# First attention: constant matmuls, weights loaded in pieces, score matmuls reordered; last stage: one rounding pass

## The diff under test

The 3 MB load of the last stage's weights becomes 12 loads of 256 KB, one in each of the batches 1 to 12 and behind the shifted rows of that batch; ScalarE sums each piece by itself in the batch after it, and the sums are combined one batch later than before. Ahead of batch 0 TensorE waits for the maxima of 14 units and then does 16 matmuls on constant data (`occupy`, 512 columns, 32-bit reduced); in the last batch of the first attention, where pass one has no more work, it does 2 at each of eight places. In each quarter the four pass-one matmuls that used array rows 0 to 63 and 64 to 127 change places: those of rows 64 to 127 now come right behind pass two of rows 0 to 63 and ahead of `weigh`, those of rows 0 to 63 behind pass two of rows 64 to 127. In the last stage `quantise` is one VectorE instruction that writes 32-bit values with the rounding constant still in them; the transposes take 32-bit data, and ScalarE takes the constant off when it evacuates them. The reciprocal is taken of the largest value itself.

```diff
@@ -28,6 +28,8 @@
 N_CONSTS = 5
+BIT_PIECES = 12
+BURST, LAST_FILL = 16, 2
 STAGE_COLS = 3072
@@ -114,11 +116,13 @@
     bit_f = sb("bit_f", [P, 3, 2 * FF])
-    bit_sum = sb("bit_sum", [P, 3])
-    bit_abs = sb("bit_abs", [P, 2 * FF], BF16)
+    bit_sum = sb("bit_sum", [P, BIT_PIECES])
+    bit_total = sb("bit_total", [P, 3])
+    bit_abs = sb("bit_abs", [P, FF // 2], BF16)
     bit_scale = sb("bit_scale", [P, 3])
...
     ones = sb("ones", [P, P])
+    filler = sb("filler", [P, 2 * D], F32R)
 
@@ -132,9 +136,10 @@
         shift_in p2_ready exp_done v_psum vst_done pv_done out_done factor_chain factor_done
-        fin_done act_set bit_in bit_mean bit_chain bit_scaled""".split()
+        fin_done act_set bit_mean bit_chain bit_scaled""".split()
     s = {n: sem(n) for n in names}
     x_in = [sem(f"x_in{i}") for i in range(4)]
+    bit_in = [sem(f"bit_in{i}") for i in range(2)]
     dist_in = [sem(f"dist_in{i}") for i in range(SLOTS)]
@@ -223,12 +228,13 @@
                     load_ctx(b + 3)
-                if b == 1:
-                    sp.dma_start(bit_f[:], shared["bit_dram"].rearrange("i p n -> p i n")).then_inc(s["bit_in"], 16)
                 if ready(b - 1):
...
                     shift(b + 1)
+                if 1 <= b <= BIT_PIECES:
+                    i, cols = (b - 1) // 4, slice((b - 1) % 4 * (FF // 2), ((b - 1) % 4 + 1) * (FF // 2))
+                    sp.dma_start(bit_f[:, i, cols], shared["bit_dram"][i, :, cols]).then_inc(bit_in[b % 2], 16)
                 if ready(b - 1):
@@ -255,7 +261,7 @@
             def pass1(n, unit):
-                g, pair = unit // 2, unit % 2
+                g, pair = unit // 2, 1 - unit % 2
                 if unit == 0:
@@ -303,33 +309,43 @@
             wait(pe, s["weights_in"], 64)
+            def occupy(pair, count):
+                for _ in range(count):
+                    nc.tensor.matmul(p1[pair][:, 0:2 * D], filler[:, 0:P], filler[:], start=True, stop=True)
+
             for b in range(-4, B + 1):
+                if b == 0:
+                    wait(pe, s["max_done"], 14)
+                    occupy(0, BURST)
                 for q in range(4):
...
                         pass2(b, 4 * q + 1)
+                    n, unit = (b + 1, 6) if q == 0 else (b + 2, 2 * q - 2)
+                    if ready(n):
+                        pass1(n, unit)
+                    elif b == B - 1:
+                        wait(pe, s["max_done"], 8 * B)
+                        occupy(0, LAST_FILL)
                     if q == 0 and ready(b - 1):
...
                         weigh(b, q - 1)
-                    n, unit = (b + 1, 6) if q == 0 else (b + 2, 2 * q - 2)
                     if ready(b):
                         pass2(b, 4 * q + 2)
-                    if ready(n):
-                        pass1(n, unit)
-                    if ready(b):
                         pass2(b, 4 * q + 3)
...
                         pass1(n, unit + 1)
+                    elif b == B - 1:
+                        occupy(1, LAST_FILL)
                     if q == 0 and ready(b + 3):
                         project_qk(b + 3)
-                    elif q == 0 and b == B - 3:
-                        wait(pe, s["act_set"], 4)
-                        wait(pe, s["dve_set"], 2)
+                    elif q == 0 and b == B - 2:
+                        wait(pe, s["act_set"], 1 + BIT_PIECES)
                         wait(pe, s["vst_done"], b + 1)
-                        nc.tensor.matmul(misc[:, 0:3], ones[:], bit_sum[:], start=True, stop=True).then_inc(s["bit_mean"], 1)
+                        nc.tensor.matmul(misc[:, 0:BIT_PIECES], ones[:], bit_sum[:], start=True, stop=True).then_inc(s["bit_mean"], 1)
                     elif q == 1 and ready(b + 1):
-                        if b == B - 3:
+                        if b == B - 2:
                             wait(pe, s["bit_chain"], 1)
@@ -387,9 +403,12 @@
                 dve.wait_ge(s["bit_mean"], 1)
-                nc.vector.tensor_scalar(shared["bit_mean"][:], misc[:, 0:3], 1.0 / (D * FF), Q_EPS,
+                nc.vector.tensor_reduce(bit_total[:], misc[:, 0:BIT_PIECES].rearrange("p (i k) -> p i k", i=3),
+                                        AX.X, ALU.add).then_inc(s["bit_chain"], 1)
+                dve.wait_ge(s["bit_chain"], 1)
+                nc.vector.tensor_scalar(shared["bit_mean"][:], bit_total[:], 1.0 / (D * FF), Q_EPS,
                                         ALU.mult, ALU.max).then_inc(s["bit_chain"], 1)
-                dve.wait_ge(s["bit_chain"], 1)
+                dve.wait_ge(s["bit_chain"], 2)
                 nc.vector.reciprocal(bit_scale[:], shared["bit_mean"][:]).then_inc(s["bit_chain"], 1)
@@ -404,14 +423,16 @@
                 if i == 2:
+                    wait(dve, s["bit_chain"], 3)
                     nc.vector.tensor_scalar(w, w, bit_scale[:, i:i + 1], ROUND, ALU.mult, ALU.add).then_inc(s["bit_scaled"], 1)
...
                 if i == 2:
-                    wait(dve, s["bit_chain"], 5)
+                    wait(dve, s["bit_chain"], 6)
                     nc.vector.tensor_scalar(shared["bit_w"][i][:], w, ROUND, None, ALU.subtract)
...
             nc.vector.memset(one_rows[:], 1.0).then_inc(s["dve_set"], 1)
+            nc.vector.memset(filler[:].bitcast(F32), 1.0)
             nc.vector.memset(ones[:], 1.0).then_inc(s["dve_set"], 1)
@@ -434,7 +455,7 @@
                         low_part(b + 3)
-                    if q == 0 and b == B - 3:
+                    if q == 0 and b == B - 2:
                         bit_scales()
@@ -474,19 +495,20 @@
 
-            def sum_bit_weights(i):
-                act.wait_ge(s["bit_in"], 16)
-                wait(act, s["act_set"], i + 1)
-                nc.scalar.activation(bit_abs[:], bit_f[:, i, :], ACT.Abs,
-                                     accum_out=bit_sum[:, i:i + 1]).then_inc(s["act_set"], 1)
+            def sum_bit_weights(k):
+                i, cols = k // 4, slice(k % 4 * (FF // 2), (k % 4 + 1) * (FF // 2))
+                wait(act, bit_in[(k + 1) % 2], half_of(k))
+                wait(act, s["act_set"], k + 1)
+                nc.scalar.activation(bit_abs[:], bit_f[:, i, cols], ACT.Abs,
+                                     accum_out=bit_sum[:, k:k + 1]).then_inc(s["act_set"], 1)
 
...
                 w = bit_f[:, i, :]
-                wait(act, s["bit_chain"], 2)
+                wait(act, s["bit_chain"], 3)
                 nc.scalar.activation(w, w, ACT.Identity, scale=bit_scale[:, i:i + 1], bias=magic[:, 0:1]).then_inc(s["bit_scaled"], 1)
...
             def place_bit_weights(i):
-                wait(act, s["bit_chain"], 3 + i)
+                wait(act, s["bit_chain"], 4 + i)
                 nc.scalar.activation(shared["bit_w"][i][:], bit_f[:, i, :], ACT.Identity, bias=magic[:, 1:2])
@@ -504,10 +526,10 @@
                             evacuate(b - 1)
+                        if k == 13 and 2 <= b < 2 + BIT_PIECES:
+                            sum_bit_weights(b - 2)
                     if q == 0 and ready(b + 3):
                         high_part(b + 3)
-                if 3 <= b < 6:
-                    sum_bit_weights(b - 3)
             for i in range(2):
@@ -1652,19 +1674,21 @@
     hqs = sb("hqs", [P, B])
-    hq = [sb(f"hq{i}", [P, FF], BF16) for i in range(2)]
+    hq = [sb(f"hq{i}", [P, FF]) for i in range(2)]
+    down_unit = sb("down_unit", [P, 1])
+    magic_neg = sb("magic_neg", [P, 1])
     hq_t = [sb(f"hq_t{i}", [P, FF], BF16) for i in range(2)]
...
     u_ps = ps("u", FF)
-    h_tr = ps("h_tr", FF, BF16)
+    h_tr = ps("h_tr", FF)
     x_tr = ps("x_tr", 2 * P, BF16)
...
     names = """set_done aggr sqrt_done x_chain square_done xq_done xq_steps rq_done w_chain xt_ready xt_read
-        g_ready u_ready silu_done h_done sq_done max_done ms_done pow_done h_chain hs_done hq_done
+        g_ready u_ready silu_done h_done sq_done max_done ms_done pow_done h_chain hq_done
         ht_ready ht_read y_ready x_done stored""".split()
@@ -1705,7 +1729,7 @@
                 for c in range(HCH):
-                    last = nc.tensor.transpose(h_tr[:, c * P:(c + 1) * P], hq[b.parity][:, c * P:(c + 1) * P], ident[:])
+                    last = nc.tensor.transpose(h_tr[:, c * P:(c + 1) * P], hq[b.parity][:, c * P:(c + 1) * P], ident_f[:])
                 last.then_inc(s["ht_ready"], 1)
@@ -1726,7 +1750,7 @@
 
-            pe.wait_ge(s["set_done"], 5)
+            pe.wait_ge(s["set_done"], 7)
             transpose_x(fixed(0))
@@ -1749,6 +1773,8 @@
             nc.vector.tensor_copy(ident[:], ident_f[:]).then_inc(s["set_done"], 1)
+            nc.vector.memset(magic_neg[:, 0:1], -ROUND).then_inc(s["set_done"], 1)
+            nc.vector.tensor_scalar(down_unit[:], wmean[:, 2:3], gates[:, 3:4], 1.0 / 127, ALU.mult, ALU.mult).then_inc(s["set_done"], 1)
             for b in range(B):
@@ -1796,6 +1822,7 @@
                 wait(dve, s["sq_done"], b.number - 1)
+                wait(dve, s["hq_done"], b.number - 1)
```

(19 more changed lines are left out.)

## What the kernel has to compute

```python
x = x + tanh(g_xattn[0]) * attn0(layernorm(x), ctx, mask)
x = x + tanh(g_ffn[0])   * mixture(layernorm(x))          # 8 experts, top 2, and a shared one
x = x + tanh(g_xattn[1]) * attn1(layernorm(x), ctx)       # 16 heads of 128, 4 key heads
x = x + tanh(g_ffn[1])   * bitlinear_ffn(layernorm(x))

def attn0(target, source, mask):        # 16 heads of 8 channels, 256 positions of 128 channels
    q, k, v = Wq @ target + bq, Wk @ source + bk, Wv @ source + bv
    dot = einsum('bhdt,bhds->bhts', q, k) / sqrt(8)
    m = mask[..., None] * mask[..., None, :]
    amap = softmax(m * dot - (1 - m) * 1e6) * m
    return einsum('bhts,bhds->bhdt', amap, v)

def bitlinear_ffn(x):                   # 256 -> 1024 -> 256
    return bitlinear(silu(bitlinear(x, w_gate)) * bitlinear(x, w_up), w_down)

def bitlinear(x, w):
    x = x * rsqrt(mean(x * x) + 1e-6)
    s = 127 / max(max|x|, 1e-5);   xq = round(clip(x * s, -128, 127)) / s
    t = 1 / max(mean|w|, 1e-5);    wq = round(clip(w * t, -1, 1)) / t
    return xq @ wq.T
```

## Where the time went without the edit

| What | Value |
|---|---|
| Median of 3 runs | 1270.06 us (1256.22 to 1270.16) |
| Profiled execution, its own time | 1268.01 us |
| Span of its profile | 1266.1 us |
| Mean granted clock of TensorE | 0.92 |
| Busy: TensorE, VectorE, ScalarE, GpSimd | 1105.0, 830.8, 571.3, 264.0 us |
| Last stage's weights (a_bit_f) | one DMA of 3072 KB, 11.6 us from issue to landing |
| DMA share and rate, 75 to 80 us | 0.96, 390 GB/s |
| Granted clock 190 to 280 us | 1.00 |
| Busy VectorE, 1180 to 1200 us | 18.47 of 20 us |

### Its profile

How to read it: one execution, slowest core, us unless ns; L and a number is a source line. 1 busy time by engine, 2 the same in 40 slices (tenths; PEclk the granted TensorE clock), 3 DMA queues, 4 the chain that set the end, 5 groups by cost and what they waited for, 6 DMA issues and landing times. The chain is left out here.

```text
span 1266.1 us, 20363 instructions
## 1 busy us (share of the span) xinstructions
PE 1105.0 (87%) x6718; PEld 797.4 (63%) x6718; DVE 830.8 (66%) x1481; ACT 571.3 (45%) x1004; POOL 264.0 (21%) x383
## 2 busy tenths in 40 slices
PE   2779999994599999999998579999999999995675
PEld 1445556652276667667675358888888888873343
DVE  6756578872565555445534567777877788775996
ACT  0355567776334223223222444445444455443664
POOL 3111112110000000000000223334333343332661
PEclk9976579997699999999999689999999999998987
DMA  4342223221331100000000300000000000000000
GB/s 133 128 168 63 84 72 112 90 82 36 101 88 38 51 1 1 0 0 0 1 1 4 110 20 5 10 5 4 4 4 8 4 4 4 0 1 1 14 25 29
DMA packets 40256, 47.62 MB, mean 38 GB/s; under 512 B 8401, under 2 KB 34082, under 8 KB 39778
## 3 DMA queue, kind: packets, MB, share of 16 engines
q1 hardware_dynamic: 40194, 46.82, 11.7%
HBM read 27.21 MB, written 6.68 MB: 27 GB/s over the span
## 5 line engine op out<-in xcount | busy, mean ns | idle before, releaser
L364 DVE TENSOR_REDUCE a_mx<-a_p 128x4 f32<-128x1024 f32 x128 | 151.6, 1220 | 54.2 <-PE a_p L265 54.2
L464 ACT ACTIVATE a_probs<-a_p 128x512 f32<-128x512 f32 x256 | 140.1, 594 | 79.4 <-PE a_p L287 77.3
L1578 POOL TENSOR_SCALAR c_ms<-c_ssq 128x4 f32<-128x4 f32 x80 | 16.3, 204 | 614.5 <-DVE c_ssq L1329 614.5
L894 DVE TENSOR_TENSOR m_sg<-m_sg,m_u 128x512 f32<-128x512 f32 x68 | 46.8, 688 | 147.1 <-PE m_u L703 139.3
L993 ACT ACTIVATE m_sg<-m_g 128x512 f32<-128x512 f32 x68 | 40.6, 598 | 215.1 <-PE m_g L703 215.0
L287 PE MATMUL a_p<-a_stack 32*128 32x256 f32 x512 | 100.4, 371 | 20.0 <-DMA a_stack<-a_top 11.1
L287 PEld LDWEIGHTS a_p<-a_stack 32*128 32x128 f32 x512 | 66.6, 216 | 71.4 <-ACT a_probs L464 40.9
L1170 PE MATMUL c_pj<-c_w_hi,c_in_hi 128*128 128x512 f32 x192 | 85.2, 444 | 11.5 <-DVE c_w_lo L1312 7.5
L1475 ACT ACTIVATE c_sq<-c_pj 128x512 f32<-128x512 f32 x80 | 47.8, 597 | 101.2 <-PE c_pj L1172 101.2
L1242 PE MATMUL c_out<-c_w_hi,c_o_hi 128*128 128x256 f32 x256 | 86.2, 337 | 1.7 <-DVE c_o_lo L1367 1.7
L300 PE MATMUL a_pv<-a_probs,a_vst 128*32 128x256 f32 x1024 | 83.4, 452 | 1.2 <-ACT a_probs L464 1.2
(11 more groups left out here) (241 smaller groups left out, 2690.7 us busy)
## 6 DMA issues: line engine op xcount, KB each, us to landing
a_stack<-a_split SPq DMA_DIRECT2D x48, 256.0 KB
stage<-in_mix_w_dram SPq DMA_DIRECT2D x17, 384.0 KB, 3.1
stage<-in_att_w_dram SPq DMA_DIRECT2D x10, 512.0 KB, 4.4
a_out_dram<-a_heads_out SPq DMA_DIRECT2D x16, 256.0 KB, 2.3
a_bit_f<-in_bit_w_dram SPq DMA_DIRECT2D x1, 3072.0 KB, 11.6
x<-in_x_dram SPq DMA_DIRECT2D x4, 512.0 KB, 4.1
a_ctx<-in_ctx_dram SPq DMA_DIRECT2D x4, 512.0 KB, 5.1
a_val<-a_out_dram SPq DMA_DIRECT2D x16, 128.0 KB, 2.8
```

The lines of the kernel that those rows point to most:

```text
L364: nc.vector.tensor_reduce(out, p1[pair][:].rearrange("p (i c s) -> p i c s", i=2, c=2), AX.X, ALU.max, negate=True).then_inc(s["max_done"], 1)
L464: nc.scalar.activation(probs[g % 2][:, j, :, :].rearrange("p c t -> p (c t)"), p2[k % 2][:], ACT.Exp).then_inc(s["exp_done"], 1)
```

## Forecast, written ahead of the run

TensorE was taken to pace the first attention's loop with ScalarE and VectorE, and VectorE to bound the last stage. 1270 - 31 - 6.5 - 8 - 9 + 4 = 1220 us, likeliest 1224 with one clock dip, range 1203 to 1252 us.

## Measured

Faster: a run takes 3.5% less time than it did.

The kernel after takes 1219.26 us (median of 10 runs, 1216.48 to 1221.44) against 1265.38 us before (10 runs, 1256.22 to 1280.16): a ratio of 0.9647, 95% interval 0.9617 to 0.9678, 46 us less. Another execution of the kernel after on record, at a mean granted clock of 0.952, took 1227.21 us. The profiled execution took 1219.78 us, its span is 1218.0 us, its mean granted clock 0.96 (before 0.92).

What follows compares the result with a forecast made beforehand.

Steps and rivals of the forecast that it cites:

- the whole slow stretch: First attention, 84 to 176 us at clock 0.57: load pieces remove a 6.5 us wait; if the clock holds, 31 us less.
- The order of the score matmuls: Steady part of the first attention: score matmuls put ahead of the weighing win 0.5 us a batch, 8 us over 16.
- The reason given first: Steady part: each half group's wait of about 0.4 us for an exponential would be mostly covered by four score matmuls.
- The second reason: Steady part of the first attention: matmuls of different array rows overlap; no size of its own.
- The burst: First attention: 16 added matmuls of 512 columns, one every 0.23 us at full clock, cost an estimated 4 us.
- one such dip: The clock may still dip once, making the likeliest time 1224 us where the sum gives 1220.
- The last stage: Bound by VectorE: one pass (858 ns) stays, the other (737 ns) goes; 0.6 us a batch, 9 us less.
- The fear that this chain would take part of the gain back: Last stage: finished row through evacuation, square and silu comes close to VectorE's shorter period, so only 0.6 us a batch counted.
- The way to slower: First attention, 190 to 280 us: TensorE idles more, loses its clock, 46 us more; without the 31 us won, about 1296 us.

## Review

### Why the prediction was right, and which step was not

**The time.** Forecast were 1224 us, between 1203 and 1252, from 1270; measured were 1219.26 us. The main cause was seen as one of the clock, and it is: in the first attention 92 us that had run at a granted clock of 0.57, with 641 matmuls, run at 1.00 with 1013. The first attention is 36.7 us shorter, the last stage 11.6 us, and the rest of the kernel is unchanged.

**What holds the clock: this step failed.** The prediction laid the whole slow stretch to the 3 MB load, behind which TensorE idled 6.5 us, and let the loads in pieces win 6.5 and 31 us. With the one load put back in an otherwise complete change the kernel took 1227.33 us, so the pieces are worth 8.1 us there, about the wait of 7.36 us, and not 37.5. What the prediction did not name, and gave no term, are the sums of absolute values: three instructions that hold ScalarE for 2.1 us each, where the kernel after has twelve of 0.8 us. Behind a large one TensorE waits 0.88 us for an exponential, and its clock went from 1.00 to 0.50 in six of seven cases; behind the small ones it never did.

How much of the gain is due to the sums and how much to the order of the score matmuls depends on which is counted first. With the one load and nothing else changed:

| | Old order | New order |
|---|---|---|
| Three large sums | 1261.55 us (before) | 1239.61 us |
| Twelve small sums | 1243.99 us | 1232.5 us |

The small sums bring 17.6 us in the old order and 7.1 us in the new one, the new order 21.9 us with large sums and 11.5 us with small ones, both together 29 us. (The last kernel was timed in another set, beside 1260.13 us.) So no single piece of the change carries the gain. Its main cause is that the clock stays up in the loop that feeds TensorE, because ScalarE is no longer held for 2.1 us at a time and because the new order makes what falls remain short. The complete change with large sums was not run.

That the time came out is in part luck: the change took the large sums away together with the large load, and the prediction credited all of it to the load. A change with the load in 12 pieces and three large sums, then in later batches, took 1257.26 us, a ratio of 0.9964 whose interval (0.9913 to 1.0014) holds no change. In its profile the first attention is still 12.5 us shorter; its third sum came just ahead of the last batch, which then ran at half clock.

The profile of before splits in the same way. Counted from one `a_split` pair (ScalarE's copies of a batch's projections, one pair a batch) to the next, six batches from 68.78 to 186.00 us take 21.7, 21.2, 17.3, 21.5, 21.5 and 14.0 us, 36.4 us more than six of 13.47 us. The first two, with the wait for the load and ahead of any sum, hold 16.0 us of that; the three with the sums (122.83, 144.24 and 165.72 us) hold 19.9 us. With small sums alone the wait is still there, and two batches of 22.6 and 14.9 us are all that is left, 10.6 us over. So of the 16.0 us too some 5 us are no fixed price of the wait: ahead of any sum the clock came back 31 us after it in the one profile and 10 us after it in the other.

The Trainium skill, in "TensorE: Matmul & The Clock Gate", section "Part 1: The HAM clock gate (the "warmup" mystery)", says that an idle array falls to half its clock and that sustained activity releases it. The trace agrees with the fall (0.50 behind a wait of 6.52 us). With the release it does not agree as far as the busy share goes: the clock stayed at 0.50 from 128 to 172 us with TensorE shown busy nearly throughout. It also fell behind a 2 us stretch with 1.12 us busy. So the busy share of a profile does not tell what clock is granted.

**The order of the score matmuls: right in size, wrong in one of its reasons.** 8 us were forecast. With the old order in an otherwise complete change the kernel took 1227.58 us, 8.3 us more. At full clock a batch went from 13.47 to 13.02 us, 0.45 us where 0.5 were counted. The reason given first was that the wait for an exponential would be mostly covered. It was not: over two batches at full clock TensorE's matmuls waited 0.6 us for exponentials before (212.94 to 239.90 us) and 1.7 us after (148.78 to 174.81 us), and its weight loads 3.6 and 5.6 us. What shrank is TensorE's own busy time, from 26.37 to 24.31 us. The second reason holds: four pass-two matmuls that took 0.89 us alone at 222.53 us now run beside pass-one matmuls of other rows. With the new order, large sums and no sum under way, a batch even took 12.87 us; each small sum makes TensorE wait 0.68 us there, and the batch takes 13.02 us. The order does more while the clock is shaky, which was not foreseen: put into the kernel before by itself, large sums and all, it brought 1239.61 us, 22 us less, as batches next to a large sum then took 14.3 to 14.9 us. The Trainium skill, same page, section "Part 3: Packing small matmuls — row/col tiling", says that matmuls in different row groups run at the same time; here a pass-one and a pass-two matmul start 10 ns apart, before (221.26 and 221.27 us) as after.

**The burst: right that it costs about 4 us.** Without it the kernel took 1214.94 us, 4.3 us less. Its 16 matmuls of 512 columns took 5.40 us, 0.34 us each and not the 0.23 us counted. It held nothing up: without it the clock was 1.00 in every ten us from 50 to 200, with it 0.83 in those from 60, behind a wait of 2.99 us. For one such dip the prediction had allowed 4 us; a second came in the last batch, 0.83 in the ten us from 250.

**The constant matmuls of the last batch: left out of the sum.** A quarter of that batch took 3.10 us before and takes 3.76 us with them at full clock, some 2.6 us in the four. They were not taken out in a run of their own. But of the six kernels without them four fell to a clock of 0.50 for most of the last batch, with quarters of 4.55 us; before and the one with new order and small sums did not. From the last `a_split` to the start of the mixture the five kernels with them took 68.4 to 70.0 us, the two that kept the clock without them 66.7 and 66.9, the four that lost it 70.8 to 79.0 us (the last with a large sum in this stretch). So they seem to cost some 2 us, and to save more where the clock would fall. The 17.6 us of the small sums alone are what is left after such a loss of 4.6 us at the end.

**The last stage: right, a little low.** 9 us were forecast, 11.6 us came. In the profiles of five kernels with the new last stage it takes 95.0 to 95.1 us, in those of five with the old one beside other parts of the change 105.1 to 105.9 us, and 106.7 us in that of before, so 10 to 11 us are the change's own. Eight 32-bit transposes take 1.04 us at full clock where eight of 16 bit took 0.61 us, and the evacuation 1.11 against 1.02 us. The fear that this chain would take part of the gain back was mostly idle: ScalarE made VectorE wait 7.5 us in all, against 4.6 us before.

**The way to slower** that was named, that TensorE would idle more with the new order and lose its clock in the steady part as well, did not come: its busy share there fell from 97% (87.51 of 90 us) to 91% (43.63 of 48 us), and the clock stayed at 1.00.

**One way through the gain.** From 1261.55 us before: small sums, 1243.99; the new order as well, 1232.5; burst, last batch and last stage as well, 1227.33; the load in pieces as well, 1219.26 us. Taken in another sequence the shares differ, as the table above shows, and the medians are from four sets of runs.

### What to carry to other kernels

Look for every instruction that holds an engine of TensorE's feedback loop for longer than the loop has slack, even if it is cheap in the sum: against twelve of 0.8 us, three of 2.1 us cost here about 17 us in the old order and 7 us in the new one. The twelve are not free where the loop is tight: 0.15 us a batch in the new order (13.02 against 12.87 us), nothing in the old one (13.49 against 13.47 us). Where a clock falls, list all that happened just ahead of each fall in the stretch, and not only ahead of the first. Before a share of the gain is given to one part, take it out with and without its neighbours. And an experiment that puts a part back has to put back all that came with it: six kernels here carried the small sums along, and their part stood out only when they were changed alone.

### What the runs showed of the hardware

- At a granted clock of 0.50 the old loop can go on for long: batches of 21.5 us follow each other, with TensorE shown busy 9.7 to 10 of 10 us. In the steady part the clock came back each time, with small sums within some 25 us of the fall; in the last batch of four kernels it did not come back while the first attention lasted.
- Like waits do not always have like results. With the new order and large sums TensorE was busy 1.13 us in the two us from 112 and again in the two from 126, each time with a wait of 0.87 us; behind the first the clock stayed at 1.00, behind the second it fell. A wait of 1.25 us for the stack took it down where only the load and the sums were in pieces (0.83 in the ten us from 60), and one of 1.92 us did not in the complete change with the one load (1.00 there). What decides it stays open.
- How long the clock stays down behind the same wait varies. Taking a stretch's clock as a mix of 1.00 and 0.50, with the new order it was back some 3.5 us after the wait had ended at 85.86 us (7.36 us long), 3.5 us after one that had ended at 83.85 us, and 10 us after one that had ended at 80.84 us; with the old order 10 us after (small sums alone), and 31 us after in the profile of before, ahead of its first sum. This points to the new order bringing it back sooner, but with one profile of each kernel it is not shown.
- The kernel before is slower where its clock is lower: of 19 runs in one set the three fastest (1250.29 to 1251.14 us) had a mean granted clock of 0.941, the three slowest (1268.38 to 1270.94 us) 0.918 or 0.919. Ten runs of before lie within 24 us, ten of after within 5 us.
